# Dense MLP and mixture of experts as sweeps over all tokens, with the routing done once for all tiles

**Profile.** How to read it: one execution, slowest core, us unless ns; L and a number is a source line. 1 busy time by engine, 2 the same in 40 slices (tenths; PEclk the granted TensorE clock), 3 DMA queues, 4 the chain that set the end, 5 groups by cost and what they waited for, 6 DMA issues and landing times.

```text
span 4223.8 us, 164526 instructions
## 1 busy us (share of the span) xinstructions
PE 3895.9 (92%) x66520; PEld 2777.8 (66%) x66712; DVE 3122.1 (74%) x4050; ACT 2629.2 (62%) x3841; POOL 2077.1 (49%) x2046
## 2 busy tenths in 40 slices
PE   6887677776899999999999999999999999999998
PEld 4762222454577777777777777777777777777776
DVE  4772343686778888888888888888888888888885
ACT  3224344433567777777777777777777777777775
POOL 0000000001566666666666666666666666666664
PEclk9997888999899999999999999999999999999999
DMA  2000111000222232222322222222232222232222
GB/s 93 0 0 0 40 60 49 12 0 14 53 63 69 61 81 69 73 62 67 81 72 65 66 68 77 73 66 69 60 83 72 70 60 70 75 80 60 70 63 67
DMA packets 150264, 246.17 MB, mean 58 GB/s; under 512 B 36352, under 2 KB 45312, under 8 KB 148800
## 3 DMA queue, kind: packets, MB, share of 16 engines
q1 hardware_dynamic: 150208, 245.41, 22.6%
HBM read 41.72 MB, written 2.23 MB: 10 GB/s over the span
## 4 chain that ended last, share of the span: by engine, by line
PE 83%; DVE 5%; issue 4%; ACT 3%; DMA 2%; SPq 1%; POOL 1%; DVEq 0%; ACTq 0%; POOLq 0%; PEldq 0%
PE PS L952 22%; PE PS L989 11%; PE PS L1039 9%; PE PS L1051 8%; PE PS L1024 6%; PE PS L1313 3%; PE PS L1297 3%; PE PS L1305 2%; PE PS L475 2%; PE PS L1017 2%; PE PS L497 2%; PE PS L1290 1%; PE PS L485 1%; DVE Pm L571 1%; PE PS L793 1%
## 5 line engine op out<-in xcount | busy, mean ns | idle before, releaser
L952 PE MATMUL PS<-Wqkv,xt 128*128 128x512 f32 x2304 | 1089.2, 595 | 26.1 <-DVE wmask L1798 22.6
L1190 DVE TENSOR_TENSOR m<-PS,ropel 128x1024 f32<-128x1024 f32 x768 | 903.2, 1218 | 203.9 <-ACT sqk L1062 191.1
L1240 POOL TENSOR_TENSOR m<-m 128x512 f32<-128x512 f32 x384 | 488.7, 1273 | 613.8 <-DVE m L1190 613.4
L1247 POOL TENSOR_TENSOR m<-m,rqk 128x1024 f32<-128x1024 f32 x384 | 726.4, 1902 | 87.0 <-POOL xt L1233 51.8
L952 PEld LDWEIGHTS PS<-Wqkv,xt 128*128 128x128 f32 x2304 | 401.8, 191 | 311.3 <-issue 282.8
L1241 POOL TENSOR_TENSOR m<-m 128x512 f32<-128x512 f32 x384 | 488.0, 1271 | 0.0
L1180 DVE TENSOR_REDUCE ss<-sqk 128x16 f32<-128x1024 f32 x384 | 448.6, 1210 | 0.0
L989 PEld LDWEIGHTS PS<-ident,m 128*128 128x128 f32 x3072 | 352.4, 141 | 116.6 <-issue 100.6
L1039 PE MATMUL PS<-pT,Vp 64*64 64x32 f32 x24576 | 399.8, 220 | 10.4 <-issue 8.6
L1039 PEld LDWEIGHTS PS<-pT,Vp 64*64 64x64 f32 x24576 | 380.8, 135 | 35.3 <-issue 12.2
L989 PE MATMUL PS<-ident,m 128*128 128x128 f32 x3072 | 386.8, 274 | 11.9 <-POOL m L1247 11.9
(11 more groups left out here) (217 smaller groups left out, 6634.5 us busy)
## 6 DMA issues: line engine op xcount, KB each, us to landing
Vp<-vst SPq DMA_DIRECT2D x1152, 128.0 KB
Vp<-vst SPq DMA_DIRECT2D x768, 64.0 KB
weight<-spread SPq DMA_DIRECT2D x8, 2048.0 KB, 7.1
Wqkv<-in_Wqkv SPq DMA_DIRECT2D x18, 512.0 KB, 4.8
Wo<-in_Wo SPq DMA_DIRECT2D x24, 128.0 KB, 2.8
X<-in_xT SPq DMA_DIRECT2D x1, 2048.0 KB, 8.9
out_xT<-X SPq DMA_DIRECT2D x8, 256.0 KB, 2.1
W<-in_W SPq DMA_DIRECT2D x6, 341.0 KB, 2.9
```

Of the source, the lines that this page charges most:

```text
L952: mm = pe.matmul(PS[:, bank + j, :], x, Wqkv[:, c0:c0 + GW], start=True, stop=True)
L1190: ins = dve.tensor_tensor(heads(product[:, k, :], DH), heads(two_banks((BQ, BK)[k]), DH), table, ALU.mult)
L1240: pool.tensor_tensor(r[:, :, 0:mid], r[:, :, 0:mid], w[:, :, mid:DH], ALU.add)
L1247: pool.tensor_tensor(r, r, rqk[:, half, k * HEADS:(k + 1) * HEADS].unsqueeze(2).broadcast_to([P, HEADS, DH]), ALU.mult).then_inc((t_rotq, ...
```

**Timings so far.**

| what | value |
|---|---|
| median of 3 runs | 4221.02 us |
| the profiled execution's own time | 4225.55 us |
| its span | 4223.8 us |
| mean granted TensorE clock | 0.975 |
| PE busy | 3895.9 us, 92% of the span |
| DVE / ACT / POOL busy | 3122.1 / 2629.2 / 2077.1 us |

**Computes.**

```python
h = x + cosformer_attn(rmsnorm(x, norm1_w), qkv_w, qkv_b, out_w, out_b)      # out_w, out_b: in the touched stage
m = rmsnorm(h, norm2_w)
m = jax.nn.gelu(m @ mlp_w1 + mlp_b1) @ mlp_w2 + mlp_b2                       # 128 -> 512 -> 128
attn = h + m
x = x + ga * attn
h = layernorm(x) * (1 + cb) + sb
shared_out = jax.nn.silu(h @ sw1) * (h @ sw3) @ sw2                          # 128 -> 256 -> 128
s = jax.nn.sigmoid(h @ router_w.T)                                           # 8 experts
_, topk_idx = jax.lax.top_k(s + router_bias, 2)
s_sel = jnp.take_along_axis(s, topk_idx, axis=1)
denom = s_sel.sum(axis=1, keepdims=True)
gates = jnp.where(denom > 1e-09, s_sel / (denom + 1e-09), 0.5)
comb = jnp.einsum('nke,nk->ne', one_hot(topk_idx), gates)
y = jnp.einsum('neh,ehd->ned', jax.nn.gelu(jnp.einsum('nd,edh->neh', h, ew1), approximate=False), ew2)
x = x + gb * (shared_out + jnp.einsum('ned,ne->nd', y, comb))
```

**Patch.** Both loops become straight code in sweeps over all eight groups. The MLP first takes projection, residual and root mean square norm of all groups, then Gelu and the products of all groups. The mixture of experts first takes the layer norm and the router's logits of all groups, then all 16 shared items, then all 64 expert items. The normed tokens of all groups are kept in XSF. The router's matmul has the tokens as the stationary operand and the router's weights (8 columns) as the moving one, so its logits come out with tokens on partitions; one Sigmoid serves all 32 tiles, and the routing runs once on all 32 tiles, in eight parts between the first eight shared items. The expert items have four buffers and their up products run two items ahead. The epsilon is added by the bias of Ln and no longer by VectorE, the copy of the transposed gates moves from VectorE to ScalarE, the gates have a DRAM buffer for each group, and the barrier between the two stages goes.

```diff
-        spread = nc.dram_tensor("spread", (2, EXPERTS, GW), F32, kind="Internal").ap()
+        spread = nc.dram_tensor("spread", (NG, EXPERTS, GW), F32, kind="Internal").ap()
...
-        hin = sb("hin", [P, 2, GW], scope=dense)
-        hidm = sb("hidm", [P, F_MLP, GW], scope=dense)
-        hid = sb("hid", [P, 2, GW], scope=dense)
-        hid2 = sb("hid2", [P, 2, GW], scope=dense)
...
+        sqd = sb("sqd", [P, 2, GW], scope=dense)
+        rsd = sb("rsd", [P, 2, GW], scope=dense)
+        xcd = sb("xcd", [P, 4, GW], scope=dense)
+        hid = sb("hid", [P, 4, GW], scope=dense)
+        hid2 = sb("hid2", [P, 4, GW], scope=dense)
+        sg = sb("sg", [P, NT, EXPERTS], scope=dense)
...
+        combT = sb("combT", [EXPERTS, 2, GW], scope=dense)
         weight = sb("weight", [P, 2, EXPERTS, GW], scope=dense)
+        hidm = weight
+        above, level = (weight[:, 0, 4 * k:4 * k + 4, :].rearrange("p a n -> p (a n)")
+                        .rearrange("p (t x y) -> p t x y", x=EXPERTS, y=EXPERTS) for k in range(2))
...
         def mlp_wo_pe(pe, g):
+            if g >= 2:
+                pe.wait_ge(m_h, g - 1)
+            pe.matmul(PS[:, 2 + g % 2, :], wo0[:, :], group(XSA, g), start=True, stop=True).then_inc(m_wo, 1)
...
+        def mlp_var_pe(pe, g):
+            pe.wait_ge(m_sq, g + 1)
+            if g >= 2:
+                pe.wait_ge(m_ln, g - 1)
+            pe.matmul(PS[:, g % 2, :], onesm[:, :], sqd[:, g % 2, :], start=True, stop=True).then_inc(m_var, 1)
...
+        def mlp_up_pe(pe, g):
+            pe.wait_ge(m_in, g + 1)
+            for f in range(F_MLP):
+                if g >= 1:
+                    pe.wait_ge(m_act, F_MLP * (g - 1) + f + 1)
+                pe.matmul(PS[:, 4 + f, :], mw1[:, f * P:(f + 1) * P], group(XSF, g), start=True, stop=True).then_inc(m_up, 1)
...
         def mlp_down_pe(pe, g):
+            if g >= 2:
+                pe.wait_ge(m_h2, g - 1)
+            else:
+                pe.wait_ge(m_ln, NG)
             for f in range(F_MLP):
+                pe.wait_ge(m_act, F_MLP * g + f + 1)
+                mm = pe.matmul(PS[:, g % 2, :], mw2[:, f, :], hidm[:, g % 2, f, :], start=(f == 0), stop=(f == F_MLP - 1))
+            mm.then_inc(m_y, 1)
...
+        def mlp_pe(pe):
+            for g in range(NG + 1):
+                if g < NG:
+                    mlp_wo_pe(pe, g)
+                if g >= 1:
+                    mlp_var_pe(pe, g - 1)
+            mlp_up_pe(pe, 0)
+            for g in range(NG):
+                if g + 1 < NG:
+                    mlp_up_pe(pe, g + 1)
+                mlp_down_pe(pe, g)
...
+        def mlp_root_act(act, g):
+            act.wait_ge(m_var, g + 1)
+            if g >= 2:
+                act.wait_ge(m_in, g - 1)
+            act.activation(rsd[:, g % 2, :], PS[:, g % 2, :], ACT.Ln, bias=epscol[:, 1:2]).then_inc(m_ln, 1)
+            act.wait_ge(m_ln, g + 1)
+            act.activation(rsd[:, g % 2, :], rsd[:, g % 2, :], ACT.Exp, scale=-0.5).then_inc(m_r, 1)
...
+        def mlp_act(act):
+            act.preload_act_table_set(LOG_EXP)
+            mlp_sq_act(act, 0)
+            for g in range(NG):
+                if g + 1 < NG:
+                    mlp_sq_act(act, g + 1)
+                mlp_root_act(act, g)
+            act.preload_act_table_set(GELU_TANH)
+            for g in range(NG):
+                for f in range(F_MLP):
+                    act.wait_ge(m_up, F_MLP * g + f + 1)
+                    if g >= 2:
+                        act.wait_ge(m_y, g - 1)
+                    act.activation(hidm[:, g % 2, f, :], PS[:, 4 + f, :], ACT.Gelu_apprx_tanh,
+                                   bias=cols0[:, 4 + f:5 + f]).then_inc(m_act, 1)
...
+        def mlp_dve(dve):
+            mlp_h_dve(dve, 0)
+            mlp_h_dve(dve, 1)
+            for g in range(NG):
+                if g + 2 < NG:
+                    mlp_h_dve(dve, g + 2)
+                mlp_in_dve(dve, g)
+            for g in range(NG):
+                mlp_out_dve(dve, g)
...
+        def moe_mean_pe(pe, g):
+            pe.wait_ge(m_x, g + 1)
+            if g >= 2:
+                pe.wait_ge(e_xc, g - 1)
+            pe.matmul(PS[:, 2 + g % 2, :], onesm[:, :], group(X, g), start=True, stop=True).then_inc(e_mean, 1)
...
+        def moe_var_pe(pe, g):
+            pe.wait_ge(e_sq, g + 1)
+            if g >= 2:
+                pe.wait_ge(e_ln, g - 1)
             else:
+                pe.wait_ge(m_act, F_MLP * NG)
+            pe.matmul(PS[:, 4 + g % 2, :], onesm[:, :], sqd[:, g % 2, :], start=True, stop=True).then_inc(e_var, 1)
...
         def moe_router_pe(pe, g):
+            pe.wait_ge(e_hin, g + 1)
+            pe.wait_ge(m_h2, NG)
+            for t in range(4 * g, 4 * g + 4):
+                mm = pe.matmul(PS[:, 0, t * EXPERTS:(t + 1) * EXPERTS], XSF[:, t * P:(t + 1) * P], wr[:, :], start=True, stop=True)
+            mm.then_inc(e_lg, 1)
...
+        def shared_up_pe(pe, s):
+            g, k = s // SHARED, s % SHARED
+            if s >= 2:
+                pe.wait_ge(e_mul, s - 1)
+            else:
+                pe.wait_ge(e_ln, NG)
+            pe.matmul(PS[:, 2 + s % 2, :], sw1[:, k * P:(k + 1) * P], group(XSF, g), start=True, stop=True)
+            pe.matmul(PS[:, 4 + s % 2, :], sw3[:, k * P:(k + 1) * P], group(XSF, g), start=True, stop=True).then_inc(e_u, 1)
...
+        def shared_down_pe(pe, s):
+            g, k = s // SHARED, s % SHARED
+            pe.wait_ge(e_mul, s + 1)
+            if k == 0 and g >= 2:
+                pe.wait_ge(e_x, g - 1)
+            pe.matmul(PS[:, 6 + g % 2, :], sw2[:, k, :], hid2[:, s % 4, :], start=(k == 0), stop=(k == SHARED - 1)).then_inc(e_down, 1)
...
+        def moe_weights_pe(pe, g):
+            pe.wait_ge(e_comb, 1)
+            if g >= 2:
+                pe.wait_ge(e_cTs, g - 1)
             for t in range(4):
+                mm = pe.transpose(PS[0:EXPERTS, g % 2, t * P:(t + 1) * P], comb[:, 4 * g + t, :], ident[:, :])
             mm.then_inc(e_cT, 1)
...
+        def expert_up_pe(pe, c):
+            g, k = c // EXPERTS, c % EXPERTS
+            if c >= 4:
+                pe.wait_ge(w_act, c - 3)
             else:
+                pe.wait_ge(e_mul, SHARED * NG)
+            pe.matmul(PS[:, 2 + c % 4, :], ew1[:, k, :], group(XSF, g), start=True, stop=True).then_inc(w_u, 1)
...
+        def expert_down_pe(pe, c):
+            g, k = c // EXPERTS, c % EXPERTS
+            pe.wait_ge(w_mul, c + 1)
             if k == 0:
+                if g >= 2:
+                    pe.wait_ge(w_x, g - 1)
+                else:
+                    pe.wait_ge(e_x, NG)
+            pe.matmul(PS[:, 6 + g % 2, :], ew2[:, k, :], hid2[:, c % 4, :], start=(k == 0), stop=(k == EXPERTS - 1)).then_inc(w_down, 1)
+        SHARED_ITEMS, EXPERT_ITEMS = SHARED * NG, EXPERTS * NG
+        FIRST_WEIGHTS = 9
...
+        def moe_pe(pe):
+            moe_mean_pe(pe, 0)
+            moe_mean_pe(pe, 1)
+            for g in range(NG):
+                if g + 2 < NG:
+                    moe_mean_pe(pe, g + 2)
+                moe_var_pe(pe, g)
+                if g >= 2:
+                    moe_router_pe(pe, g - 2)
+            moe_router_pe(pe, NG - 2)
+            moe_router_pe(pe, NG - 1)
+            shared_up_pe(pe, 0)
+            for s in range(SHARED_ITEMS):
+                if s + 1 < SHARED_ITEMS:
+                    shared_up_pe(pe, s + 1)
+                shared_down_pe(pe, s)
+                for g in weights_after(s):
+                    moe_weights_pe(pe, g)
+            expert_up_pe(pe, 0)
+            expert_up_pe(pe, 1)
+            for c in range(EXPERT_ITEMS):
+                if c + 2 < EXPERT_ITEMS:
+                    expert_up_pe(pe, c + 2)
+                expert_down_pe(pe, c)
...
+        def weights_after(s):
+            first = 2 * (s - FIRST_WEIGHTS)
+            return [g for g in (first, first + 1) if 0 <= g < NG]
...
+        def moe_act(act):
+            act.preload_act_table_set(LOG_EXP)
+            moe_sq_act(act, 0)
+            for g in range(NG):
+                if g + 1 < NG:
+                    moe_sq_act(act, g + 1)
+                moe_root_act(act, g)
+            act.wait_ge(e_lg, NG)
+            act.activation(sg[:, :, :].rearrange("p t e -> p (t e)"), PS[:, 0, 0:NT * EXPERTS], ACT.Sigmoid).then_inc(e_sg, 1)
+            for s in range(SHARED_ITEMS):
+                act.wait_ge(e_u, s + 1)
+                if s >= 4:
+                    act.wait_ge(e_mul, s - 3)
+                act.activation(hid[:, s % 4, :], PS[:, 2 + s % 2, :], ACT.Silu).then_inc(e_act, 1)
+                for g in weights_after(s - 1):
+                    moe_weights_act(act, g)
+            for c in range(EXPERT_ITEMS):
+                act.wait_ge(w_u, c + 1)
+                if c >= 4:
+                    act.wait_ge(w_mul, c - 3)
+                act.activation(hid[:, c % 4, :], PS[:, 2 + c % 4, :], ACT.Gelu).then_inc(w_act, 1)
...
+        def moe_spread_sp(sp):
+            def out(g):
```

(177 more changed lines are left out.)

205 lines of the change are left out of this document (58 added, 147 removed).

**Forecast.** The prediction took a PE-ACT-DVE chain to bound the old loops and PE the new product sweeps. Norm sweeps, products, shared and expert items summed to 294 us, 153 less: 4221 - 153 = 4068 us, range 4035 to 4105.

**Effect.** The kernel now needs 4.4% less time.

The changed kernel takes 4038.49 us (median of 4 runs, 4036.09 to 4041.61) against 4223.58 us of the kernel before on the same chip: ratio 0.9564, 95% interval 0.9545 to 0.9583, 185 us less. The profiled execution took 4038.72 us, its span is 4036.9 us and its mean granted TensorE clock 0.989.

The account below looks back on a forecast made before the run.

Parts of the forecast that it names:

- norm sweeps that take half as long as priced: MLP and experts' norm sweeps: half the priced time was named as still inside the range of 4035 to 4105 us.
- product sweeps at a mean clock of 0.85: Product sweeps: 224 us would become 263, giving 4107 us, just past the range's end, though said to be held.
- PE should set the pace of the product sweeps: Three product sweeps after the change: TensorE bounds them, an expert item costing PE 1.72 us, DVE 0.69.
- At the low clock: MLP norm sweep: two matmuls of 1.72 us a group against three ScalarE functions of 0.63, 28 us plus 5.
- The router's small matmuls: Experts' norm sweep: with these matmuls it was priced at 4.5 us a group, 36 us.
- Shared items: Experts' shared sweep: 48 matmuls x 0.86 = 41 us, plus 12 for gate transposes and routing.
- the 12 us beside the products: Shared sweep: 12 us for gate transposes and VectorE routing operations of 2048 elements, four times 0.69 us.
- Table loads and the spread in the chain: Loops before: a PE-ACT-DVE chain binds them, containing the next group's norm, table loads and the gates' 7.12 us spread.
- The other way round: Both stages: PE stays at half clock, norm sweeps run one chain at a time, 4262 us; chance of slower 0.02.

**Why the prediction came out right, and which of its steps did not.**

The change made the kernel 185 us faster, from 4223.58 to 4038.49 us; forecast were 153 us and 4068 us, with 4035 to 4105 as the range. The measured time lies 3.5 us inside the lower end, which stood for norm sweeps that take half as long as priced, and that is nearly what came. (The range was also said to hold product sweeps at a mean clock of 0.85; by the prediction's own sum, 4107 us, it does not.)

**The main cause.** In the kernel before, the loops made TensorE wait for other engines, and the pauses cost twice, once as idle time (126 us in the two stages, 11 after) and once as a lower granted clock in what followed (321 us busy at a mean of 0.85, 251 at 0.99 after). That the lower clock costs time of its own was tried: with 112 matmuls, whose product nobody reads, added to the pauses of the kernel before, the MLP's clock went from 0.78 to 0.99, the experts' from 0.88 to 0.97, and the kernel from 4226.05 to 4188.40 us. The pauses came from several things:

- In the MLP (142.5 to 71.1 us) the largest was a wait stricter than its buffers asked for: each up product waited for the Gelu of the block before it in the same group. Loosening it alone in the kernel before took 47.7 us out of this stage (53.6 out of the whole time), and putting it into the changed kernel cost 38. The sweeps wait for the same block of the group before. Table loads taken out alone gave this stage 19 us, and 10 where the wait was already loose (94.8 against 84.8 us); the last 14 us, down to 71.1, are left for the sweep itself and were not split further.
- In the experts (304.9 to 190.5 us) it was work for the next group in the item stream of engines that run in order, and the table loads that it brought. Taken out one behind the other, the table loads gave 21 us, the gates' spread through DRAM 17, the routing 40. The last 36 (25 of TensorE's idle time and 11 of its busy time) were not taken apart by a run. With all the rest out, TensorE's down products still waited 27.0 us for the multiplies, in the group read from the trace mostly where ScalarE ran the next group's norm first; the four buffers of the expert items, two in the kernel before, are the rival that was not tried. Nor was the barrier between the stages, where TensorE waited 1.8 us.

**"PE should set the pace of the product sweeps": right.** In the expert sweep TensorE was busy 109.9 of 110.0 us, forecast 114 with its edges; in the MLP's products 55.4 of 55.5, forecast 58.

**"At the low clock" in the norm sweeps: wrong, and this is nearly all of the miss.** They were priced at 33 and 36 us and took 17.0 and 22.6, so 29 of the 32 us by which the stages (294 forecast, 261.6 measured) were overpriced. The step took the low clock of the loops for a property of the norm work. TensorE enters the first sweep from linear attention at full clock and is busy 15.0 of 17.0 us of it, with pauses of at most 0.65 us in the trace; the clock was 1.00 in both norm sweeps. The kernel before came in at full clock as well, and its mean was 0.57 in the first 12.8 us of the MLP, 3.7 of them idle. The router's small matmuls were overpriced too: eight instructions for a group's four tiles take 0.8 us, so a group took 2.6 us in the middle of the sweep, not 4.5.

**Shared items: 53 forecast, 56.6 measured.** The routing's large operations took 2.28 us each, below the forecast of four times 0.69, and cost one pause of 0.6 us. So the 12 us beside the products were priced for a part of it that cost little. What was missing: the gates' small stores go through the same queue as the 2 MB loads of the first two groups, and TensorE stood 5.5 us for the copies behind them. And two stretches ran at a lower clock, 5.2 us at 0.67 at the start of the sweep, behind the router's small matmuls, and 3.9 us at 0.57 behind a pause of 3.12 us; by 0.86 us for a full-clock matmul they cost some 3.5 us, an estimate.

**"Table loads and the spread in the chain": right, but not the whole of it.** The forecast named the next group's norm, the table loads and the spread as what fills the chain before. Removed alone from the kernel before, loads gave 40 us and the spread 4, and both together 61. It left out the MLP's wait (47.7 us of its stage) and the routing of the kernel before (40), though the wait stood in the trace: 36.5 us of TensorE idle in front of the up products, ended by a Gelu, in a kernel with a bank of its own for each block. The sum did not suffer from it, because it priced the new sweeps from their work and did not add up what was removed.

**The other way round (half clock throughout, 4262 us)** did not come: no sweep but the shared one, at 0.94, had a mean clock below 1.00.

On the clock, the Trainium skill, page TensorE: Matmul & The Clock Gate, section Loop structure matters more than you think, says that the loop nest decides whether matmuls keep the full clock; the trace agrees, with 0.85 in the loops and 0.99 in the sweeps for nearly the same matmuls.

On table loads, the Trainium skill, page ScalarE: Activation LUTs, section What ACT_TABLE_LOAD costs, gives about 1283 ns for the load and about 1380 ns of drain beside it. The load is 1283 ns here too, but no drain is seen: in a group of the MLP before, a load starts at 381.45 us and takes 1.28, and the Gelu behind it starts at 382.75, 0.02 us later. The same page, section Rules for kernel authors, advises to do all of one table set before switching. Here 61 loads were worth 40 us in the loops, where waits stood behind some of them, and 48 loads 4 us in the sweeps, where TensorE was the bound.

**What to carry to other kernels.**

Before rebuilding a loop, read for each matmul that waits which engine released it and ask whether its buffer needed that release: one wait stricter than the buffers was worth 48 us of its stage here, more than 61 table loads (40 us). Price a new order by the work of its busiest engine, stage by stage, with the clock of a stretch that is as densely filled as the new one will be, not with that of the stretch it replaces. The chain of waits named only the later of two waits that ended together here; removing the 8.6 us per group that it laid on a transfer gave 4 us, and 20 once the table loads had gone as well.

**What the runs showed of the hardware.**

- With pauses of up to 3.3 us between bursts of matmuls (41 us idle of 142.5) the granted clock of the MLP was 0.78 in the mean, and 0.88 in the experts (85 idle of 304.9). Filling some of the pauses with matmuls whose product is not read raised it to 0.99 and made the kernel 37.7 us faster, although TensorE was then busy 44 us longer in the two stages (364.9 against 321.1 us).
- A table load of ScalarE took 1.283 us with 0.02 us to the next activation where that one waited for nothing else. Its cost was 0.66 us each on average when 61 were removed from the loops, and 0.08 us when 48 were put into sweeps that TensorE bounds.
- A 16 KB store to DRAM took 1.46 us alone and 6.5 to 6.7 us while 2 MB loads were moving through the same queue (whether it shared the engines or stood behind the load is not separated), and two such stores gave the only pauses of TensorE above 1 us in the two stages after the change (3.12 and 2.39 us).
- Not every pause brought the lower clock. In the shared sweep it was 0.57 for the 3.9 us behind the pause of 3.12 us, and 1.00 from 453.0 to 464.2 us, with the pause of 2.39 us inside.
